# A graph network on one core: a new order of instructions in the edge pass and at the begin of the node pass

**Trace summary.** The page is one execution under the profiler, slowest core; times in us unless marked ns, Lnnn a source line. Parts: engine busy times, 40 slices in busy tenths (PEclk is TensorE's granted clock), DMA queues, the critical chain, the costliest instruction groups (busy, mean ns, idle before and its releaser), DMA issues.

```text
span 3915.1 us, 52428 instructions
## 1 busy us (share of the span) xinstructions
PE 3635.4 (93%) x17105; PEld 2864.8 (73%) x17105; DVE 2867.5 (73%) x5644; ACT 2202.9 (56%) x3594; POOL 1507.3 (39%) x1747
## 2 busy tenths in 40 slices
PE   5899986999999997899889998998998898999999
PEld 4677765777777775488558756886886686887887
DVE  7665554999999996844774497776776776887777
ACT  4666664656555655644654486774443344665444
POOL 3343101656555654400520162222223565664222
PEclk9999997999999999999999998998999998999999
DMA  3233322222222225522322335663334554333233
GB/s 116 61 115 100 123 74 80 82 87 93 86 85 91 88 80 174 182 97 97 100 68 97 107 89 167 219 219 118 108 108 123 150 181 150 106 109 111 100 109 105
DMA packets 253824, 445.92 MB, mean 114 GB/s; under 512 B 63170, under 2 KB 63426, under 8 KB 253554
## 3 DMA queue, kind: packets, MB, share of 16 engines
q1 hardware_dynamic: 195314, 339.36, 25.3%
q0 software_dynamic: 58240, 103.18, 10.0%
HBM read 287.71 MB, written 238.31 MB: 134 GB/s over the span
## 4 chain that ended last, share of the span: by engine, by line
PE 74%; DVE 10%; issue 6%; ACT 5%; POOL 3%; DMA 3%; POOLq 0%; SPq 0%; ACTq 0%; DVEq 0%
PE acc L628 18%; PE acc L630 18%; PE acc L629 18%; PE tps L635 6%; DVE st_all L1496 2%; DVE kept L1405 2%; PE acc L1325 2%; POOL rr L620 1%; PE yps L1395 1%; PE yps L1399 1%; PE yps L1398 1%; DMA rr<-table,slot_src 1%; ACT rows L766 1%; PE yps L635 1%; PE acc L635 1%
## 5 line engine op out<-in xcount | busy, mean ns | idle before, releaser
L628 PE MATMUL acc<-w_hi,kz_lo 128*128 128x512 f32 x2212 | 905.3, 409 | 27.4 <-DVE kz_lo L1415 27.4
L630 PE MATMUL acc<-w_hi,kz_hi 128*128 128x512 f32 x2212 | 870.4, 394 | 0.0
L629 PE MATMUL acc<-w_lo,kz_hi 128*128 128x512 f32 x2212 | 868.3, 393 | 0.0
L620 POOL DMA_INDIRECT rr<-table,slot_src x395 | 409.1, 1036 | 875.9 <-issue 553.7
L1420 ACT ACTIVATE kz_hi<-tps 128x512 fp32r<-128x512 f32 x395 | 236.3, 598 | 620.0 <-PE tps L635 620.0
L628 PEld LDWEIGHTS acc<-w_hi,kz_lo 128*128 128x128 f32 x2212 | 420.2, 190 | 103.1 <-issue 27.2
L630 PEld LDWEIGHTS acc<-w_hi,kz_hi 128*128 128x128 f32 x2212 | 418.7, 189 | 92.6
L629 PEld LDWEIGHTS acc<-w_lo,kz_hi 128*128 128x128 f32 x2212 | 421.0, 190 | 76.7
L1405 DVE SCALAR_TENSOR_TENSOR kept<-yps,dinv,kept 128x512 f32<-128x512 f32 x474 | 354.1, 747 | 93.1 <-PE yps L1399 47.5
L635 PEld LDWEIGHTS tps<-ident,kept 128*128 128x128 f32 x1580 | 197.6, 142 | 168.4 <-DVE kept L1405 94.3
L1088 POOL TENSOR_TENSOR ln_rs<-ln_mv,minus_half 128x1 f32<-128x1 f32 x237 | 131.8, 556 | 465.4 <-DVE ln_mv L1084 465.3
(11 more groups left out here) (252 smaller groups left out, 8755.2 us busy)
## 6 DMA issues: line engine op xcount, KB each, us to landing
table<-tb SPq DMA_DIRECT2D x316, 256.0 KB, 3.4
table<-kept SPq DMA_DIRECT2D x158, 256.0 KB, 2.0
x_d<-y_buf SPq DMA_DIRECT2D x79, 256.0 KB, 3.4
table<-tb_buf SPq DMA_DIRECT2D x79, 256.0 KB, 3.6
kept<-table SPq DMA_DIRECT2D x79, 256.0 KB, 4.4
rr<-x_d SPq DMA_DIRECT2D x79, 256.0 KB, 2.9
x_d<-kept SPq DMA_DIRECT2D x79, 256.0 KB, 3.2
x_in<-x_d SPq DMA_DIRECT2D x79, 256.0 KB, 3.0
```

Source lines behind the costliest of these rows:

```text
L620: return pool.indirect_dma_start(dest, None, table[:, :], bass.IndirectOffsetOnAxis(ap=col, axis=0), bounds_check=table.shape[0] - 1, oob_ ...
L628: pe.matmul(y, lo[:, cs], wh[:, w_at + c, :], start=open_ and c == 0, stop=False)
L629: pe.matmul(y, hi[:, cs], wl[:, w_at + c, :], start=False, stop=False)
L630: last = pe.matmul(y, hi[:, cs], wh[:, w_at + c, :], start=False, stop=close and c == KC - 1)
```

**Old kernel.**

| what | value |
|---|---|
| time, median of 3 | 3918.44 us (3915.8 to 3919.97) |
| profiled execution, its own time | 3916.77 us |
| its span in the trace | 3915.1 us |
| PE / DVE / ACT / POOL busy | 93% / 73% / 56% / 39% |
| granted TensorE clock, mean | 0.97 |

**Computes.**

```python
def mish(x): return x * jnp.tanh(jax.nn.softplus(x))

h = jnp.maximum(_layernorm(x), 0.0)
edge_feat = jnp.concatenate([h[src], h[dst], edge_attr], axis=-1)   # 5000 x 1088
e1 = mish(edge_feat @ W1 + b1)
messages = mish(e1 @ W2 + b2)
agg = jax.ops.segment_sum(messages, dst, num_segments=n)
u = mish(jnp.concatenate([h, agg], axis=-1) @ W3 + b3)
y = h + (u @ W4 + b4)
x = x + layernorm(y) * gamma + beta
# then three more layers: L1 (3 weights, the first is B0 below), L2, L3
```

**Change tried.** In `edge_scalar` and `edge_vector` the first mish of each group begins at the end of the pass before, the high and low parts of e1 are made one chunk earlier, those of e2 in the even chunks, and the last four norms stand beside the message copies. The passes of the loop are ten instead of twelve: the drain is written out. There the W3 product of the last two groups runs chunk by chunk over four banks (`edge_w3_last`), that of group 8 ahead of the W2 product of group 9, which has four banks of its own (`edge_w2_last`); the first node row is loaded, normed, turned and split, the upper half of W3 is split, and B0 is turned inside the drain. Six messages have buffers of their own (`msg_row`). In the node pass W4 is split first, and the product of the first tile runs before its gathered message is added. The planning of the semaphores follows (its part of the diff is left out).

```diff
@@ -680,16 +678,21 @@
                     sp.dma_start(w_raw[:, :, :], chunks(a[L0 + "W3"][0:D, :])).then_inc(S("W3awl"), 16)
                 if g == 7:
                     table_sync(sp)
-                if g == EG + 1:
+                if g == EG - 1:
+                    sp.wait_ge(*at("Et", WC * (EG - 1)))
+                    for t in range(5):
+                        node_load(sp, t)
+                if g == EG:
                     sp.wait_ge(*at("Et", WC * EG - 1))
                     sp.dma_start(rows[:, 12:16, :], chunks(a[L0 + "W4"])).then_inc(S("W4wide_wl"), 16)
+                if g == EG + 1:
                     sp.wait_ge(*at("W3awhi", KC))
                     sp.wait_ge(*at("W3awlo", KC))
                     sp.dma_start(w_raw[:, :, :], chunks(a[L1 + "W"][0])).then_inc(S("B0wl"), 16)
                 for j in range(4):
                     k = (g - 2) * 4 + j
                     sp.wait_ge(*at("Emout", k + 1))
-                    sp.dma_start(rows_of(table, k, MSG), msg_out[:, k % 2, :]).then_inc(S(f"Emput{k % 2}"), 16)
+                    sp.dma_start(rows_of(table, k, MSG), msg_row(k)).then_inc(S(f"Emput{k % 2}"), 16)
                 if g - 2 < 8:
                     clear_spill(sp, 10 * (g - 2), min(10 * (g - 1), NT))
 
@@ -833,10 +836,8 @@
                 pe.wait_ge(*at("W3bwlo", KC))
             if j >= 2:
                 pe.wait_ge(*at("Emout", k - 1))
-            elif g + 1 < EG:
+            else:
                 pe.wait_ge(*at("Ev2", 4 * (g + 1) + j + 3))
-            else:
-                pe.wait_ge(*at("Emout", k - 1))
             if j == 0:
                 pe.wait_ge(*at("Elo2", 4 * g + 4))
             y, js = yps[k % 2][:, :], slice(j * P, (j + 1) * P)
@@ -846,11 +847,54 @@
                 last = pe.matmul(y, e2_hi[:, c, js], wd_hi[:, c, :], start=False, stop=c == KC - 1)
             last.then_inc(S("Ew3mm"), 1)
 
+        def bank3(g, j):
+            return acc[j] if g == EG - 2 else (yps + tps)[j] if g == EG - 1 else yps[j % 2]
+
+        def bank2(g, o):
+            return (yps + tps)[o] if g == EG - 1 else yps[o % 2]
+
+        def msg_row(k):
+            last = k - (ET - 6)
+            return v_buf[:, last, :] if 0 <= last < 4 else msg_out[:, k % 2, :]
+
+        def edge_w2_last(pe):
+
+            g = EG - 1
+            pe.wait_ge(*at("Elo1", 4 * g + 4))
+            for o in range(4):
+                if o < 2:
+                    pe.wait_ge(*at("Emout", 4 * (g - 2) + o + 3))
+                elif o == 2:
+                    pe.wait_ge(*at("Nzh_lo", 1))
+                y, os = bank2(g, o)[:, :], slice(o * P, (o + 1) * P)
+                for c in range(KC):
+                    pe.matmul(y, wc_hi[:, c, os], e1_lo[:, c, :], start=c == 0, stop=False)
+                    pe.matmul(y, wc_lo[:, c, os], e1_hi[:, c, :], start=False, stop=False)
+                    last = pe.matmul(y, wc_hi[:, c, os], e1_hi[:, c, :], start=False, stop=c == KC - 1)
+                last.then_inc(S("Ew2mm"), 1)
+
+        def edge_w3_last(pe, g):
+
+            for c in range(KC):
+                pe.wait_ge(*at("Elo2", 4 * g + c + 1))
+                for j in range(4):
+                    if c == 0:
+                        if g == EG - 1:
+                            pe.wait_ge(*at("Ev2", 4 * g + j + 1))
+                        else:
+                            pe.wait_ge(*at("Ev1", 4 * (g + 1) + j + 1))
+                    y, js = bank3(g, j)[:, :], slice(j * P, (j + 1) * P)
+                    pe.matmul(y, e2_lo[:, c, js], wd_hi[:, c, :], start=c == 0, stop=False)
+                    pe.matmul(y, e2_hi[:, c, js], wd_lo[:, c, :], start=False, stop=False)
+                    last = pe.matmul(y, e2_hi[:, c, js], wd_hi[:, c, :], start=False, stop=c == KC - 1)
+                    if c == KC - 1:
+                        last.then_inc(S("Ew3mm"), 1)
+
         def edge_tensor(pe):
             pe.wait_ge(s_consts, 3)
             edge_turn(pe, 0, 0)
             edge_turn(pe, 0, 1)
-            for g in range(EG + 2):
+            for g in range(EG):
                 if g < EG:
                     for c in range(WC):
                         if c + 2 < WC:
@@ -869,7 +913,14 @@
                         edge_w3(pe, g - 2, j)
                     if j >= 2 and g + 1 < EG:
                         edge_turn(pe, g + 1, j - 2)
+            edge_w3_last(pe, EG - 2)
+            pe.wait_ge(*at("Ezlo", WC * EG))
+            pe.wait_ge(*at("Nh", 1))
+            turn(pe, tps[0], h_row(0)).then_inc(S("Nt1"), 1)
+            edge_w2_last(pe)
+            pe.wait_ge(*at("Emout", 4 * (EG - 1)))
             turn_weights(pe, "B0", w_raw)
+            edge_w3_last(pe, EG - 1)
 
 
         def edge_v(dve, m, g, o):
@@ -883,7 +934,7 @@
                     dve.wait_ge(s_bias, 32)
             else:
                 dve.wait_ge(*at("Ew2mm", k + 1))
-            source, b = (acc[o], b1_col) if m == 1 else (yps[k % 2], b2_col)
+            source, b = (acc[o], b1_col) if m == 1 else (bank2(g, o), b2_col)
             dve.tensor_scalar(v, source[:, :], b[:, o:o + 1], None, ALU.add).then_inc(S(f"Ev{m}"), 1)
 
         def edge_clip(dve, m, g, o):
@@ -935,9 +986,13 @@
         def edge_out(act, g, j):
             k = 4 * g + j
             act.wait_ge(*at("Ew3mm", k + 1))
-            if k >= 2:
+            if k >= ET - 2:
+                act.wait_ge(*at_dma("Emput", k - 6, 2))
+            elif k >= ET - 6:
+                act.wait_ge(*at("Elo1", ET))
+            elif k >= 2:
                 act.wait_ge(*at_dma("Emput", k - 2, 2))
-            nc.scalar.activation(msg_out[:, k % 2, :], yps[k % 2][:, :], ACT.Copy).then_inc(S("Emout"), 1)
+            nc.scalar.activation(msg_row(k), bank3(g, j)[:, :], ACT.Copy).then_inc(S("Emout"), 1)
 
         def split_hi(act, key, hi, src, first_c, n):
             for c in range(n):
@@ -959,16 +1014,19 @@
                 edge_norm(act, 0, i)
             edge_z_scalar(act, 0, 0)
             edge_z_scalar(act, 0, 1)
-            for g in range(EG + 2):
+            for g in range(EG):
+                if g == 1:
+                    edge_mish(act, 1, 0, 0, 0)
+                    edge_mish(act, 1, 0, 0, 1)
                 for c in range(WC):
-                    if g < EG and c + 2 < WC:
+                    if c + 2 < WC:
                         edge_z_scalar(act, g, c + 2)
-                    if 1 <= g <= EG:
-                        if c < 8:
-                            edge_mish(act, 1, g - 1, c // 2, c % 2)
-                        if c >= 2 and c % 2 == 0:
-                            edge_hi(act, 1, g - 1, c // 2 - 1)
-                    if g >= 2 and c % 2 == 1:
+                    if g >= 1:
+                        if c < 6:
+                            edge_mish(act, 1, g - 1, 1 + c // 2, c % 2)
+                        if c % 2 == 1:
+                            edge_hi(act, 1, g - 1, c // 2)
+                    if g >= 2 and c % 2 == 0 and c < 8:
                         edge_hi(act, 2, g - 2, c // 2)
                     if g + 1 < EG and c >= 5:
                         edge_norm(act, g + 1, c - 5)
@@ -978,26 +1036,51 @@
                     if g == 0 and c == 8:
                         act.wait_ge(*at("W3bwl", 16))
                         split_hi(act, "W3b", wd_hi, w_raw, 0, KC)
-                if g == EG:
-                    act.wait_ge(*at("Ew1mm", WC * EG))
-                    act.wait_ge(*at("W3awl", 16))
-                    split_hi(act, "W3a", wa_hi, w_raw, 0, KC)
                 for o in range(4):
-                    if 1 <= g <= EG:
+                    if g >= 1:
                         edge_mish(act, 2, g - 1, o, 0)
                         edge_mish(act, 2, g - 1, o, 1)
-                    if g + 1 < EG:
-                        edge_norm(act, g + 1, 4 + o)
+                if g == EG - 1:
+                    break
                 for j in range(4):
                     if g >= 2:
                         edge_out(act, g - 2, j)
-                    if j >= 2 and g + 1 < EG:
+                    edge_norm(act, g + 1, 4 + j)
+                    if g >= 1 and j < 2:
+                        edge_mish(act, 1, g, 0, j)
+                    if j >= 2:
                         edge_z_scalar(act, g + 1, j - 2)
 
-            act.wait_ge(*at("W4wide_wl", 16))
-            for c in range(KC):
-                nc.scalar.activation(wa_hi[:, KC + c, :], rows[:, 12 + c, :], ACT.Copy).then_inc(S("W4whi"), 1)
+            g = EG - 1
+            for j in range(4):
+                edge_out(act, g - 2, j)
+                if j < 3:
+                    edge_mish(act, 1, g, j, 0)
+                    edge_mish(act, 1, g, j, 1)
+                if j >= 2:
+                    edge_hi(act, 2, g - 1, 2 * j - 4)
+                    edge_hi(act, 2, g - 1, 2 * j - 3)
+            edge_mish(act, 1, g, 3, 0)
+            edge_mish(act, 1, g, 3, 1)
+            for o in range(4):
+                edge_hi(act, 1, g, o)
```

(119 more changed lines are left out.)

**Effect.** Run time went down by 1.6%.

The changed kernel takes 3858.85 us (median of four, 3850.58 to 3888.79) against 3918.49 us; the ratio is 0.9843, 95% interval 0.9803 to 0.9883 (it is estimated over the executions, and so is not quite the quotient of the two medians, 0.9848). By the medians it is 60 us faster where 49 were forecast. The profiled execution took 3858.47 us, with a span of 3856.8 us.

The account below looks back on a forecast made before the run. TensorE was taken as full in the edge stage but for two small waits per pass, so only idle time can go: 23 + 30 - 4 = 49 us off 3918.4 gives 3869 us, between 3858 and 3888.

Parts of the forecast that it names:

- e2: Not a run: an edge-stage value split into high and low parts; drain forecast laid out 4 us until its split.
- The passes: Edge passes: an earlier e1 split and moved norms close the waits before W2 and W3 products nearly everywhere, -23 us.
- Pass 1: Pass 1: no W3 product covers the norms and early mish now standing before the first z copy, +4 us.
- The drain: Last W3 matmul of pass 9 to end of first node sum: 53 us instead of 83, so -30 us.
- the first wait: Drain: W2 of the last group waits 19.8 us for its e_lo; the W3 of group 8 would fill it.
- Behind it: Node stage behind the drain: it just starts earlier.
- The way to the slower side: Late z copies: eight passes gain a 5 us wait, drain gives half; about 3947 us; chance of slower 0.03.

**Why the prediction fell short: the idle time was found, the clock behind it was not counted.**

The cause of the outcome is idle time of TensorE taken out of the edge pass, in two places: the staggered passes (32.5 us) and the drain behind them (29.6 us). No work was taken away. Up to the first node tile 62.0 us are won; the whole kernel shows 60 by the medians. The forecast was 49: 23 from the passes, 30 from the drain, 4 lost in pass 1. The passes gave 9.5 us more, the 4 us were not lost, and the drain gave 0.4 less.

**The passes: forecast 23 us, measured 32.5.** The mechanism was right: the e1 split one chunk earlier closes the wait of the W2 product, the norms moved beside the message copies close that of the W3 product. The failed step is this term of the sum: it priced a wait at its own length and put the granted clock behind it at nothing. From the turn behind pass 1 to the last W3 product of pass 9 the windows view has, before and after:

```profile
134.80:578.30 443.50, 418.18 (x1912) 337.68 (x1912) 249.45 (x488) 288.60 (x477) 120.41 (x103) 0.98 0.29 94
```

```profile
134.50:545.50 411.00, 410.98 (x1912) 336.19 (x1912) 254.76 (x497) 290.64 (x483) 118.68 (x107) 0.99 0.33 104
```

The matmuls are as many, 1912. Of the 32.5 us, 25.3 are waits, and 7.2 are time that the same matmuls took longer. 5.1 of the 7.2 are the clock: in three places it fell to 1.2 GHz for 3.4 us right behind a wait of 1.8 us, at 1.7 us each. The last 2.1 are the rest of two smaller things. A wait moves the starts of the matmuls by some 0.2 us more than the length listed for it (the one of 1.81 us at 276.46 us stands between starts 2.21 us apart, where 0.23 is the rule, and the next start comes after 0.31), some 3.3 us over fifteen waits; against that the changed kernel loses 1.2 us behind its longer wait of pass 1, as told below. With the norms alone put back the waits were 13.2 us and the loss 20.3; with the mish after W1 and the splits of e1 and e2 alone put back into their old order they were 16.2 and 24.5: four falls of the clock each, at either kind of wait. In four traces without waits there (the changed kernel twice, the new passes with the old drain, the changed kernel with the drain's products in the old order) the clock did not fall once.

**Pass 1: forecast 4 us lost, measured none on balance.** The wait for the first z copies grew, from 6.6 to 8.9 us, and the clock behind it stayed low until 140.0 us for 137.9, which costs 1.2 us more: 3.5 us in all, near the forecast. But the wait began 2.6 us earlier, at 125.6 for 128.2 us (a wait for last_sum ahead of it, for one, was 2.0 for 3.9 us), and pass 2 went on at 134.5 us as before (134.8). That the loss was made good was luck and not forecast; why the stretch ahead is shorter was not tried. What lengthens the wait is the early mish, not the norms: with the norms alone put back it was 9.2 us, with the early mish taken out it was 6.5.

**The drain: forecast 30 us, measured 29.6.** From the last W3 matmul of pass 9 to the end of the first node sum, before and after:

```profile
578.29:661.26 82.97, 46.66 (x180) 36.33 (x181) 28.93 (x51) 40.30 (x68) 8.65 (x10) 0.75 0.33 116
```

```profile
545.50:598.87 53.37, 42.47 (x181) 33.43 (x181) 25.08 (x41) 34.53 (x60) 5.70 (x5) 0.92 0.47 159
```

TensorE's idle time went from 36.3 us (waits of 19.8, 3.8, 7.3 and 5.4) to 10.9 (3.4 and 7.5): 25.4 us of the gain. The other 4.2 are the same matmuls at a mean granted clock of 0.92 for 0.75. The drain was laid out as 53 us and took 53.4, step by step (the forecast in brackets): 3.4 us until the first e2 split (4), 13.0 for the W3 of group 8 at a clock that fell once (11), 11.6 for the turn and W2 (12), 1.75 for the turn of B0 (2.5), 11.3 for the last W3 (11.5), 10.2 to the gathered row (10), 2.06 for the closing sum (2).

The forecast put the first wait, 19.8 us, down to the order of the products: the W3 of group 8 would fill it. That is a part of it only. With the new passes and the old drain this wait was 14.0 us, so 5.8 come from the first mish, which now runs in the pass before. With only the W2 product put ahead of the W3 of group 8 again it was 10.2 us, where the changed kernel has 3.4, so the order is worth 6.8. The 3.8 us between were not traced to one move. In that last run the first node tile's turn came 15.5 us later, since a load of B0 was late by 6.7 us as well.

**Behind it: forecast no change; measured 62.0 us at the first node tile and 58.3 at the end of the span.** 1.3 of the 62 us go in the first node tiles, where the clock falls once more at 624.7 us, and the remaining 60.7 stand unchanged to the end of the node pass at 1485 us; the rest moves in the later layers. That these alone can move the time by 26 us, two executions of the changed kernel showed, alike within 0.3 us up to the first node tile. So the 60 us of the whole are less sure than the 62 of the edge pass: when the changed kernel was run again its median was 3881.4 us against 3924.9, 43.5 us less by the medians (a quotient of 0.9889); the ratio estimated over the executions was 0.9854 (0.9791 to 0.9917), close to that of the first measurement.

**The way to the slower side**, by which z copies that come late in every pass would eat the gain, did not come: they cost no wait after pass 1.

**What to carry to other kernels.**

A short wait of a full TensorE is worth more than its length, here up to one and a half times (20.3 us lost for 13.2 us of waits), since the clock can fall behind it; look at the starts of the matmuls behind a wait before pricing it. Where two stages drain, run what needs nothing of the last group into the wait for the last group, and check that no load stands in a queue behind a store that the new order makes late (6.7 us here). When two executions of one kernel differ by as much as the change is worth, compare them at a landmark inside the trace.

**What the runs showed of the hardware that was not expected.**

The granted clock fell to 1.2 GHz for 3.4 us at waits of only 1.8 to 2.9 us, in a stretch where TensorE was otherwise full. Where one wait stood in each pass it did so at four of seven (in both such runs), and where two did at three and two of fifteen. All but one of these falls came behind the end of the wait; one began 0.3 us before it. What decides which wait draws a fall stays open. The falls repeated with the same kernel: two executions of the changed kernel had them at 549.6 and 549.5 us, 594.0 and 593.9, 624.7 and 624.6.
